# Sending tokens to the experts straight from the store of tokens, with norm and weight applied on arrival

## Chip, cores and metric

One core of a Trainium2 chip runs the whole program in one launch. The metric is the device time in microseconds. TensorE (PE; PEld is its weight load), VectorE (DVE), ScalarE (ACT), GpSimd (POOL) and SyncE (SP) run their own instruction streams, which are ordered by semaphores.

## The reference, cut to what matters

16 images of 128 channels and 32 x 32 places are 16,384 tokens of 128 words, in fp32.

```python
x = x + conv_0(ln_c(x), ...)                     # L0: squeeze, smoothing, 3x3 attention
t = tokens(x)
t = t + ffn_0(ln_t(t), Wg, W1, W2, W3, b3)       # 8 experts of 384, top 2, weights by softmax
x = images(t)
x = x + conv_1(ln_c(x), codebook, bias)          # 7x7 depthwise
t = tokens(x)
t = t + ffn_1(ln_t(t), gate_w, w1, b1, w2, b2)   # 8 experts of 512, top 2, places limited
...
ln_t(v) = (v - mean(v)) / sqrt(var(v) + 1e-5)    # over the 128 words of a token
ffn_0: act = silu(h) * g;  out = sum_e C[e] * (act_e @ W2[e])
```

In the second layer an expert takes at most 2,560 rows; later ones get weight 0.

## The kernel before

The tokens stay in SBUF as `xt`, 128 blocks of 128 tokens (a token a partition, 128 words behind each other). Each layer's routing (`route`) works on one half, 64 blocks: r = 0 and 1 in the first layer, 2 and 3 in the second. It gives each token's first and second place (`slot[:, k, blk]`) and weight. Rows travel through DRAM: GpSimd sends 128 rows with one indirect DMA to their places in `slots_0` (half 0), `slots_1` (half 1) or `slots_cap` (second layer); SP loads them again expert by expert; after the expert GpSimd sends the outcome rows to `results`, at the place that the row's id says; SP loads those in token order and they are added to `xt`. A row has 132 words: the normalised token and its id, 2 x token + k.

The order of work:

- The conv stage (`pipeline`, `visit`) goes through the images in pairs. `route(0)` runs on VectorE after visit 5 and `route(1)` after the last visit.
- Sends of half 0: `first_rows` on GpSimd normalises a block into two rows (L602) and copies the ids (L604); `first_sends` sends them (L613). Three blocks are in flight. They run beside the rest of the conv stage.
- First expert layer, two groups of 136 tiles (`turn_tiles`, a tile is 128 rows of one expert). SP loads a tile (L409), TensorE transposes it (L866), ScalarE copies it out (L1160), TensorE makes h and g (L896, L905), ScalarE silu (L1152), VectorE adds the bias to g (L1567) and multiplies (L1571), TensorE transposes the product (L871), ScalarE copies (L1156), TensorE goes down (L880), VectorE copies the outcome (L1556), GpSimd sends it (L627). All in a software pipeline with two buffers.
- In group 0, VectorE makes half 1's rows behind every second tile (`make_pieces`, L1541, L1543, L1544), and GpSimd sends one of them ahead of each outcome (`piece_out`, L586). In group 1, VectorE adds half 0's results to `xt` chunk by chunk (`chunk_sum`, `add_expert` L1594, times the weight).
- Sums of half 1 (L1594, L1657; ScalarE weighs the second results, L1208; GpSimd adds a bias, L659), the 7x7 conv, the router of the second layer (`router`), which makes rows for the second layer between its own steps, and then the loop that makes the others (`two_pieces`); GpSimd sends 256 times (L586).
- Second expert layer, 40 quads of four tiles: SP loads, TensorE transposes (`quad_up`, L1000), up (L1020), gelu (L1262), down (L1007), VectorE adds the bias (`last_bias`, L1739), GpSimd sends four times (L679). Last the results are added and written out.

Of the kernel before, what the change touches and what calls it, by code (L numbers as in the profile page):

```python
# [104 lines left out]
E8 = 8  # L105
# [16 lines left out]
BESIDE = 2  # L122
TURN4 = 4 * KB
ROUTE_BESIDE = 6
# [3 lines left out]
ROW_W = 132  # L128
NOWHERE = 1 << 20
EARLY_RING = 3  # L130
SENT_FIRST = [len(range(q // 2, GB, EARLY_RING)) if q < 2 * EARLY_RING else 0 for q in range(8)]
# [16 lines left out]
def metaformer(nc, x, se_w1, se_b1, se_w2, se_b2, down_w, gus, moe_wg, moe_w1, moe_w2, moe_w3, moe_b3,  # L148
               codebook, conv_bias, gate_w, ffn_w1, ffn_b1, ffn_w2, ffn_b2, out):
    hid = se_w1.shape[0]  # L150
    with ExitStack() as ctx:
# [14 lines left out]
        xt = arena.take(NBLK, P)  # L166
# [5 lines left out]
        ln_mean = arena.take(NBLK)  # L172
        ln_rstd = arena.take(NBLK)
# [18 lines left out]
        row_id = arena.take(2, NBLK)  # L192
        fill = arena.take(ROW_W)
        piece = arena.take(4, ROW_W)
        piece_slot = arena.take(4)
# [33 lines left out]
        piece_early = arena.take(2, ROW_W)  # L229
# [14 lines left out]
        y_tile = [arena.take(P) for _ in range(RING)]  # L244

# [17 lines left out]
        piece_more = arena.take(4, ROW_W)  # L263
        more_slot = arena.take(4)
# [6 lines left out]
        quad_in = [arena.take(QT, ROW_W) for _ in range(CT // QT)]  # L271
        quad_t = [arena.take(QT * P) for _ in range(2)]
# [4 lines left out]
        fin_t = [arena.take(KB // 2 * P) for _ in range(2)]  # L277
        var_r = arena.take(TURN4)
# [3 lines left out]

        def piece_of(q):
            return (piece[:, q:q + 1, :], piece_slot[:, q:q + 1]) if q < 4 else (piece_more[:, q - 4:q - 3, :], more_slot[:, q - 4:q - 3])

        def sent(r, turn, q):

            if r == 1:
                return SENT_FIRST[q] + turn
            return SENT_FIRST[q] + (GB // 2 if q < 4 else 0) + (r - 2) * (GB // 4) + turn // 2  # L290
# [9 lines left out]
        code_idx = piece[:, 0, 0:8]  # L300
        code_val = piece[:, 0, 8:16]
        tap_w = piece[0:KER * KER, 1, 0:P]
        tap_sign = piece[0:KER * KER, 2, 0:P]
        gus_s = xt[:, 0:8 * KB, :].rearrange("p (j k) c -> p j (k c)", j=8)
        dw_s = xt[:, 64:66, :].rearrange("p a b -> p (a b)")
        w1t = xt[:, 66, :]
        tap_line = xt[:, NBLK - 2 * KB:NBLK - KB, :].rearrange("p a b -> p (a b)")[:, 0:KER * DX].rearrange("p (a b) -> p a b", a=KER)
# [28 lines left out]
        def _(sp):  # L336
# [66 lines left out]

            turns = TILES0 // RING
# [25 lines left out]
            for q in range(2 * EARLY_RING):  # L430
                sp.wait_ge(sem(f"piece_out{q}"), 16 * SENT_FIRST[q])
# [87 lines left out]
        def _(pool):  # L519
# [99 lines left out]
            for n in range(GB):  # L619
                first_sends(n)  # L620
                if n + 2 < GB:
                    first_rows(n + 2)
# [1171 lines left out]
```

## Time and profile before

| | |
|---|---|
| median of 3 runs | 2678.89 us (2672.10 to 2684.72) |
| the profiled execution | 2682.07 us |
| its span | 2680.1 us |
| mean granted clock of TensorE, as a share of full speed | 0.835 |
| instructions | 40926 |

The span goes from the first instruction to the last; the execution's own time is 2.0 us longer. A row of the timeline tells when an instruction began, how long it took, and in brackets how long its engine was idle before it and what ended that. "issue" is time in which the engine waited for nothing that the profile shows; "remote" is a releaser that the profile does not know. Where a row says "x8", eight instructions of the line are taken together.

### The profile page before, as it was taken

The numbers are of one execution on the slowest core, as the hardware profiler recorded it, in microseconds if no ns is written. First come the engines' busy times: TensorE is split into PE (matmuls) and PEld (weight loads), VectorE is DVE, ScalarE is ACT, GpSimd is POOL, SyncE is SP. The second block draws the span as 40 slices with busy tenths as digits, with TensorE's granted clock in tenths as the row PEclk, the third lists the DMA queues.
The fourth block names the chain that finished last, engine by engine and source line by source line (L and its number), as shares of the span: only waits on it lengthen the run. The fifth ranks groups of instructions, "written<-read, shape, count | busy, mean of one in ns | idle before, by whom it ended". The sixth has DMA issues, their size and how long they took to land.

```text
span 2680.1 us, 40926 instructions
## 1 busy us (share of the span) xinstructions
PE 1777.4 (66%) x9815; PEld 1339.0 (50%) x9816; DVE 1220.0 (46%) x4062; ACT 728.3 (27%) x1551; POOL 1081.1 (40%) x1139
## 2 busy tenths in 40 slices
PE   4998886992078878878999995089300000999963
PEld 4777775771055555555666664089200000777742
DVE  4465557645044444444666665824832221000037
ACT  1223231321033323323444443501100000444422
POOL 2000003777845555553333335200366666455530
PEclk8999998996598888889999998599655555999975
DMA  2115455466112222223433442354011100232348
GB/s 97 56 48 96 91 93 106 96 122 163 41 49 52 51 52 53 52 53 82 99 90 87 97 97 68 108 116 95 25 49 45 35 8 17 65 90 81 90 138 270
DMA packets 273187, 215.94 MB, mean 81 GB/s; under 512 B 65377, under 2 KB 249462, under 8 KB 272842
## 3 DMA queue, kind: packets, MB, share of 16 engines
q1 hardware_dynamic: 208842, 147.30, 24.3%
q0 software_dynamic: 30464, 55.50, 6.6%
q10 hardware_dynamic: 33792, 12.06, 1.8%
q8 instruction: 43, 0.70, 0.1%
q14 instruction: 46, 0.38, 0.0%
HBM read 109.67 MB, written 104.17 MB: 80 GB/s over the span
## 4 chain that ended last, share of the span: by engine, by line
PE 42%; issue 24%; DVE 9%; DMA 8%; POOL 5%; another core or an unknown queue 5%; DVEq 3%; ACT 3%; SPq 2%; POOLq 0%; ACTq 0%
PE zp L1007 5%; PE tp L1020 5%; PE zp L716 5%; PE tp L905 4%; PE tp L880 4%; PE tp L896 3%; PE zp L871 3%; DMA slots<-arena 3%; POOL slots L613 3%; DMA out<-arena 2%; DVE arena L1567 2%; POOL arena L602 2%; PE tp L798 1%; PE gp L813 1%
## 5 line engine op out<-in xcount | busy, mean ns | idle before, releaser
L627 POOL DMA_INDIRECT results<-arena x272 | 265.8, 977 | 478.2 <-DVE arena L1556 347.3
L1567 DVE TENSOR_TENSOR arena<-tp,arena 128x384 f32<-128x384 f32 x272 | 151.9, 558 | 489.2 <-PE tp L905 307.4
L586 POOL DMA_INDIRECT slots_cap<-arena x256 | 250.7, 979 | 272.0 <-DVE arena L1544 191.7
L880 PE MATMUL tp<-arena 128*128 x1632 | 247.4, 290 | 87.7 <-ACT arena L1156 78.8
L880 PEld LDWEIGHTS tp<-arena 128*128 128x128 f32 x1632 | 215.8, 201 | 142.1 <-issue 138.6
L716 PE MATMUL zp<-arena 128*128 128x256 f32 x1024 | 245.1, 393 | 30.0 <-ACT arena L1061 29.5
L602 POOL TENSOR_SCALAR arena<-arena 128x256 f32<-128x256 f32 x64 | 80.7, 1260 | 454.3 <-DVE arena L1501 422.3
L1000 PE MATMUL gp<-arena 128*128 128x128 f32 x160 | 25.0, 279 | 335.4 <-DMA arena<-slots_cap 335.4
L1156 ACT ACTIVATE arena<-zp 128x384 f32<-128x384 f32 x272 | 133.8, 492 | 400.3 <-PE zp L871 262.0
L896 PE MATMUL tp<-arena 128*128 x544 | 234.9, 515 | 4.1 <-ACT arena L1160 3.5
L905 PE MATMUL tp<-arena 128*128 x544 | 236.3, 518 | 0.0
L716 PEld LDWEIGHTS zp<-arena 128*128 128x128 f32 x1024 | 197.5, 196 | 63.3 <-ACT arena L1061 31.5
L679 POOL DMA_INDIRECT results<-arena x160 | 155.7, 973 | 159.4 <-DVE arena L1739 120.0
L1000 PEld LDWEIGHTS gp<-arena 128*128 128x128 f32 x160 | 20.7, 145 | 358.2 <-issue 358.2
L871 PE MATMUL zp<-arena 128*128 128x128 f32 x816 | 154.5, 300 | 38.1 <-DVE arena L1571 32.4
L1541 DVE TENSOR_SCALAR arena<-arena 128x256 f32 (+1 forms) x192 | 81.8, 426 | 206.3 <-issue 116.4
L1571 DVE TENSOR_TENSOR arena<-arena 128x384 f32<-128x384 f32 x272 | 152.3, 560 | 15.4 <-ACT arena L1152 7.0
L1007 PEld LDWEIGHTS zp<-arena 128*128 128x128 f32 x1280 | 148.9, 191 | 18.8 <-issue 18.8
L1739 DVE TENSOR_TENSOR arena<-zp,arena 128x512 f32<-128x512 f32 x40 | 27.7, 692 | 282.9 <-PE zp L1007 276.4
L1262 ACT ACTIVATE arena<-tp,arena 128x512 f32<-128x512 f32 x160 | 110.2, 689 | 160.9 <-PE tp L1020 154.4
L1020 PE MATMUL tp<-arena 128*128 128x512 f32 x320 | 152.8, 601 | 0.8 <-ACT arena L1255 0.8
L896 PEld LDWEIGHTS tp<-arena 128*128 128x128 f32 x544 | 107.9, 202 | 89.2 <-issue 31.9
(250 smaller groups left out, 3300.7 us busy)
## 6 DMA issues: line engine op xcount, KB each, us to landing
arena<-results SPq DMA_DIRECT2D x48, 512.0 KB, 5.6
slots<-arena SPq DMA_DIRECT2D x8, 2244.0 KB, 17.9
arena<-slots SPq DMA_DIRECT2D x272, 66.0 KB
arena<-taps SPq DMA_DIRECT2D x64, 224.0 KB, 4.7
slots_cap<-arena SPq DMA_DIRECT2D x16, 660.0 KB
arena<-slots_cap SPq DMA_DIRECT2D x40, 264.0 KB
arena<-in_x SPq DMA_DIRECT2D x8, 1024.0 KB, 5.8
arena<-arena SPq DMA_DIRECT2D x128, 64.0 KB
```

The source lines that it names most:

```text
L586: g.indirect_dma_start(slots[min(r, 2)], bass.IndirectOffsetOnAxis(ap=place.bitcast(U32), axis=0), row[:, 0, :], None, bounds_check=slots[ ...
L627: g.indirect_dma_start(results, bass.IndirectOffsetOnAxis(ap=tile_in[q][:, P:P + 1].bitcast(U32), axis=0), y_tile[q], None, bounds_check=2 ...
L679: g.indirect_dma_start(results, bass.IndirectOffsetOnAxis(ap=quad_in[m][:, q, P:P + 1].bitcast(U32), axis=0), y_quad[u][:, q, :], None, bo ...
L716: t.matmul(dst, wg[:, j, k, :], xs[c][:, :, k, 0:P], start=(k == 0), stop=False)
L871: m = t.transpose(zp[u][:, P * c:P * c + P], act_h[u][:, P * c:P * c + P], ident)
L880: m = t.matmul(tp[1][:, 512 * u + F0:512 * u + F0 + P], act_t[u][:, c, :], m2_s[:, bass.ds(e, 1), c, :], start=(c == 0), stop=(c == FC0 - 1))
L896: t.matmul(tp[0][:, 512 * u:512 * u + F0], tok_t[u], m1_s[:, bass.ds(e[2] * F0, F0)], start=True, stop=True).then_inc(sem("h_done"), 1)
L905: t.matmul(tp[1][:, 512 * u:512 * u + F0], tok_t[u], m3_s[:, bass.ds(e[2] * F0, F0)], start=True, stop=True).then_inc(sem("g_done"), 1)
L1007: m = t.matmul(zp[u][:, P * q:P * q + P], hid_t[u][:, c, P * q:P * q + P], fw2[s][:, c, :], start=(c == 0), stop=(c == FC1 - 1))
L1020: t.matmul(tp[c // 2][:, 512 * (c % 2):512 * (c % 2) + 512], fw1[s][:, P * c:P * c + P], quad_t[u], start=True, stop=True).then_inc(sem("h ...
L1567: v.tensor_tensor(act_g[u], tp[1][:, 512 * u:512 * u + F0], b3_s[:, bass.ds(e * F0, F0)], ALU.add).then_inc(sem("g_biased"), 1)
L1571: v.tensor_tensor(act_h[u], act_h[u], act_g[u], ALU.mult).then_inc(sem("act_ready"), 1)
```

## The change

A token's block is now 134 words from the next. Behind the 128 words stand the id, 1 / deviation, -mean / deviation, the first place, the first weight, and the second weight less the first. These words are filled by the conv visits, `route` and `router`. GpSimd sends the 134 words of each block straight from the store, twice, for all four halves; up to eight sends are in flight. Nothing makes rows any more, on GpSimd or VectorE.

On arrival: ScalarE normalises a tile into `tok_n` two tiles ahead, and TensorE transposes that. VectorE compares the place in the row with the place where it lies (`flag`); if they differ it is the token's second row. From that come the weight (`row_weight`) and the address in `results` (`row_at`), and VectorE scales the outcome instead of copying it. In the second layer VectorE normalises quads (`quad_norm`), two ahead. Results of the first layer come weighed, so `add_expert` is one plain addition for all blocks of a chunk, and ScalarE weighs nothing. The store is now named `rows` and `xt` is its first 128 words of each block.

```diff
-ROW_W = 132
+ROW_W = P + 6
+ID, RSTD, SHIFT, SLOT0, W0, DW = range(P, ROW_W)
-EARLY_RING = 3
+SENDS_AHEAD = 8
...
-        xt = arena.take(NBLK, P)
+        rows = arena.take(NBLK, ROW_W)
+        xt = rows[:, :, 0:P]
...
@@ SP @@
+            def all_sent(stages):
+                for j in range(SENDS_AHEAD):
+                    sp.wait_ge(sem(f"sent{j}"), 16 * stages * (2 * GB // SENDS_AHEAD))
-            for q in range(2 * EARLY_RING):
-                sp.wait_ge(sem(f"piece_out{q}"), 16 * SENT_FIRST[q])
+            all_sent(1)
             repeat(sp, 0, turns, lambda turn: load_tiles(0, turn))
...
@@ GpSimd @@
-            first_rows(0)
-            first_rows(1)
             for n in range(GB):
-                first_sends(n)
-                if n + 2 < GB:
-                    first_rows(n + 2)
+                for k in range(2):
+                    send(0, n, k)
...
+            def send(r, n, k):
+                m, j = min(r, 2), 2 * GB * r + 2 * n + k
+                blk = GB * (r % 2) + n
+                if j >= SENDS_AHEAD:
+                    pool.wait_ge(sem(f"sent{j % SENDS_AHEAD}"), 16 * (j // SENDS_AHEAD))
+                g.indirect_dma_start(slots[m], bass.IndirectOffsetOnAxis(ap=slot[:, k, blk:blk + 1].bitcast(U32), axis=0),
+                                     rows[:, blk, :], None, bounds_check=slots[m].shape[0] - 1, oob_is_err=False
+                                     ).then_inc(sem(f"sent{j % SENDS_AHEAD}"), 16)
...
-            with pool.Fori(0, 2 * GB // RING) as turn:
+            for turn in range(2 * GB // RING):
                 for q in range(RING):
-                    piece_out(1, RING // 4 * turn + q // 4, q % 4)
+                    send(1, RING // 2 * turn + q // 2, q % 2)
                     result_out(turn, q)
...
             for r in (2, 3):
-                with pool.Fori(0, GB // 4) as turn:
-                    for q in range(8):
-                        piece_out(r, 2 * turn + q // 4, q)
+                pool.wait_ge(sem("slots_ready"), r + 1)
+                for n in range(GB):
+                    for k in range(2):
+                        send(r, n, k)
...
@@ ScalarE @@
+            def tok_n_out(g, turn, q):
+                act.wait_ge(sem(f"tile_in{q}"), 16 * (g * turns + turn + 1))
+                A(tok_n[q % 2], tile_in[q][:, 0:P], ACT.Identity, bias=tile_in[q][:, SHIFT:SHIFT + 1],
+                  scale=tile_in[q][:, RSTD:RSTD + 1]).then_inc(sem("tok_n_ready"), 1)
                     hidden_out(T, u)
+                    if not (last and q >= RING - 2):
+                        tok_n_out(g, turn + (q + 2) // RING, (q + 2) % RING)
...
@@ VectorE: conv visit, behind the statistics @@
+                    o.step(v.tensor_copy(rows[:, blks, ID], row_id[:, blks]))
+                    o.link(v.scalar_tensor_tensor(out=rows[:, blks, SHIFT], in0=mean_f, scalar=-1.0, in1=rows[:, blks, RSTD],
+                                                  op0=ALU.mult, op1=ALU.mult))
@@ route, r < 2 @@
+                            o.link(v.tensor_copy(rows[:, half, SLOT0], pick))
+                            dve.wait_ge(sem("weighed"), r + 1)
+                            o.step(v.tensor_copy(rows[:, half, W0], weight[:, 0, half]))
+                            o.step(v.tensor_tensor(rows[:, half, DW], weight[:, 1, half], weight[:, 0, half], ALU.subtract))
...
+            def flag(g, turn, q):
+                n = RING * turn + q
+                dve.wait_ge(sem(f"tile_in{q}"), 16 * (g * turns + turn + 1))
+                v.tensor_tensor(second[:, q:q + 1], tile_in[q][:, SLOT0:SLOT0 + 1], own[:, bass.ds(n, 1)], ALU.not_equal
+                                ).then_inc(sem("flagged"), 1)
+            def row_weight(T, q):
+                dve.wait_ge(sem("flagged"), T + 1)
+                v.scalar_tensor_tensor(out=y_w[:, q:q + 1], in0=tile_in[q][:, DW:DW + 1], scalar=second[:, q:q + 1],
+                                       in1=tile_in[q][:, W0:W0 + 1], op0=ALU.mult, op1=ALU.add).then_inc(sem("w_own"), 1)
...
-                v.tensor_copy(y_tile[q], tp[1][:, 512 * u + F0:512 * u + F0 + P]).then_inc(sem("y_ready"), 1)
+                v.tensor_tensor(row_at[:, q:q + 1].bitcast(I32), tile_in[q][:, ID:ID + 1], second[:, q:q + 1], ALU.add)
+                dve.wait_ge(sem("w_own"), T + 1)
+                v.tensor_scalar(y_tile[q], tp[1][:, 512 * u + F0:512 * u + F0 + P], y_w[:, q:q + 1], None, ALU.mult
+                                ).then_inc(sem("y_ready"), 1)
...
                                     ).then_inc(sem("g_biased"), 1)
+                    flag(g, turn, q)
...
                     v.tensor_tensor(act_h[u], act_h[u], act_g[u], ALU.mult).then_inc(sem("act_ready"), 1)
+                    row_weight(T, q)
-                    if pieces and q % 2:
-                        make_pieces(1, RING // 4 * turn + q // 4, q // 2 % 2)
...
+                at = xt[:, bass.ds(place[u].shape[1] * n, place[u].shape[1]), :]
+                return v.tensor_tensor(at, at, place[u][:, :, which, :], ALU.add)
...
             router(0)
             router(1)
             route(2)
-            router(2, beside=True)
-            router(3, beside=True)
-            made = BESIDE * 2
-            route(3, lambda j: two_pieces(2, made + j, j % 2))
...
+            router(2)
+            router(3)
+            route(3)
...
+            def quad_norm(pair, n):
+                Q, m, u = 2 * per * pair + n, n % per, n % 2
+                dve.wait_ge(sem(f"quad_in{m}"), 16 * (2 * pair + n // per + 1))
+                v.tensor_tensor(quad_second[:, m, :], quad_in[m][:, :, SLOT0], own[:, bass.ds(QT * Q, QT)], ALU.not_equal
+                                ).then_inc(sem("quad_flagged"), 1)
...
+                for q in range(QT):
+                    last = v.tensor_scalar(quad_n[u][:, q, :], quad_in[m][:, q, 0:P], quad_in[m][:, q, RSTD:RSTD + 1],
+                                           quad_in[m][:, q, SHIFT:SHIFT + 1], ALU.mult, ALU.add)
```

## Rows read from the trace of the kernel before

**Rows 1.** The page, part 1: busy us, share of the span, instructions of each engine.
```profile
PE 1777.4 (66%) x9815; PEld 1339.0 (50%) x9816; DVE 1220.0 (46%) x4062; ACT 728.3 (27%) x1551; POOL 1081.1 (40%) x1139
```

**Rows 2.** Stages: us; busy us PE, PEld, DVE, ACT, POOL; clock; DMA; GB/s.
```profile
442.00:656.00 214.00, 160.82 (x896) 132.20 (x896) 138.26 (x456) 52.89 (x86) 161.54 (x181) 0.87 0.58 125
656.00:735.00 79.00, 0.45 (x1) 0.18 (x1) 0.00 (x0) 0.08 (x1) 68.09 (x77) 0.50 0.13 38
735.00:1245.00 510.00, 407.67 (x1903) 280.48 (x1903) 213.99 (x600) 154.78 (x409) 261.04 (x264) 0.90 0.22 53
1245.00:1655.00 410.00, 370.51 (x1904) 251.15 (x1904) 267.54 (x920) 187.61 (x472) 132.67 (x136) 0.99 0.39 90
1655.00:1747.00 92.00, 0.18 (x1) 0.18 (x2) 71.70 (x216) 44.73 (x128) 34.26 (x17) 0.50 0.35 101
...
1899.00:2273.00 374.00, 3.78 (x4) 1.18 (x4) 126.64 (x537) 0.40 (x2) 250.72 (x256) 0.50 0.10 29
2273.00:2590.00 317.00, 301.60 (x1760) 220.77 (x1760) 27.70 (x40) 133.74 (x203) 155.74 (x160) 0.97 0.29 79
```

**Rows 3.** Waits of the whole span: engine, line, releaser: us, times, longest.
```profile
PE gp L1000 <- DMA arena<-slots_cap: 335.4, 1, 335.4
...
PE gp L866 <- DMA arena<-slots: 91.9, 3, 90.3
...
POOL slots_cap L586 <- DVE arena L1544: 191.7, 20, 157.6
...
DVE arena L1567 <- remote: 122.7, 28, 6.1
```

**Rows 4.** Timeline: start us, us, engine, line, operation, [idle before <-releaser].
```profile
442.18 1.23 POOL L602 TENSOR_SCALAR arena<-arena 128x256 f32<-128x256 f32 x1 [422.30 <-DVE arena L1501]
...
655.75 0.20 DVE L1501 CAST arena<-arena 128x64 int32<-128x64 f32 x1
...
730.16 0.97 POOL L613 DMA_INDIRECT slots<-arena  x1 [0.30 <-issue]
...
738.73 0.56 DVE L1567 TENSOR_TENSOR arena<-tp,arena 128x384 f32<-128x384 f32 x1 [82.78 <-PE tp L905]
```

**Rows 5.** Timeline of group 0, 757 to 768.
```profile
757.40 0.16 DVE L1543 COPY arena<-arena 128x2 int32<-128x2 int32 x1
...
757.47 0.16 DVE L1544 COPY arena<-arena 128x2 int32<-128x2 int32 x1
...
758.07 0.97 POOL L627 DMA_INDIRECT results<-arena  x1 [3.88 <-DVE arena L1544]
...
758.96 0.56 DVE L1571 TENSOR_TENSOR arena<-arena 128x384 f32<-128x384 f32 x1
...
764.51 0.97 POOL L586 DMA_INDIRECT slots<-arena  x1 [0.31 <-issue]
...
767.04 0.56 DVE L1567 TENSOR_TENSOR arena<-tp,arena 128x384 f32<-128x384 f32 x1 [4.10 <-remote]
```

**Rows 6.** Timeline of the router and the second layer's sends.
```profile
1898.71 0.20 DVE L1523 CAST arena<-arena 128x64 int32<-128x64 f32 x1
...
1906.60 1.00 POOL L586 DMA_INDIRECT slots_cap<-arena  x1 [157.55 <-DVE arena L1544]
...
1938.74 1.91 PE L837 MATMUL gp<-arena 128*128 128x512 f32 x2
...
1940.69 0.47 DVE L1474 TENSOR_TENSOR_SCAN arena<-arena,gp 128x64 f32<-128x64 f32 x2 [2.39 <-PE gp L837]
...
2270.81 0.97 POOL L586 DMA_INDIRECT slots_cap<-arena  x1 [0.30 <-issue]
```

**Rows 7.** Timeline of the second-half sums.
```profile
1676.99 2.19 DVE L1594 SCALAR_TENSOR_TENSOR arena<-arena 128x128 f32 x8
...
1679.30 1.23 DVE L1657 TENSOR_TENSOR arena<-arena 128x1024 f32 x1
...
1691.76 3.93 DVE L1594 SCALAR_TENSOR_TENSOR arena<-arena 128x128 f32 x8
```

More of the change, by code:

```diff
@@ L191, in metaformer @@
         weight = arena.take(2, NBLK)
-        row_id = arena.take(2, NBLK)
+        row_id = arena.take(NBLK)
+        own = arena.take(max(TILES0, E8 * CT))
         fill = arena.take(ROW_W)
-        piece = arena.take(4, ROW_W)
-        piece_slot = arena.take(4)
         routing = arena.at
@@ L244, in metaformer @@
         y_tile = [arena.take(P) for _ in range(RING)]
+        tok_n = [arena.take(P) for _ in range(2)]
+        second = arena.take(RING)
+        y_w = arena.take(RING)
+        row_at = arena.take(RING)
         mean_2, rstd_2 = arena.take(2 * KB), arena.take(2 * KB)
@@ L271, in metaformer @@
         quad_in = [arena.take(QT, ROW_W) for _ in range(CT // QT)]
+        quad_n = [arena.take(QT, P) for _ in range(2)]
+        quad_second = arena.take(CT // QT, QT)
+        quad_at = arena.take(CT // QT, QT)
         quad_t = [arena.take(QT * P) for _ in range(2)]
@@ L1524, in route @@
                         if k == 0:
-                            o.link(last)
+                            o.step(last)
+                            o.link(v.tensor_copy(rows[:, half, SLOT0], best))
                         else:
@@ L1589, in add_expert @@
             def add_expert(n, u, which, place):
-                blocks = place[u].shape[1]
-                for k in range(blocks):
-                    at = flat(xt[:, bass.ds(blocks * n + k, 1), :])
-                    last = v.scalar_tensor_tensor(out=at, in0=place[u][:, k, which, :],
-                                                  scalar=weight[:, which, bass.ds(blocks * n + k, 1)],
-                                                  in1=at, op0=ALU.mult, op1=ALU.add)
-                return last
+                at = xt[:, bass.ds(place[u].shape[1] * n, place[u].shape[1]), :]
+                return v.tensor_tensor(at, at, place[u][:, :, which, :], ALU.add)
             def scales(o, mean, rstd, blocks, begin, end, chunks):
@@ L1681, in _, with router @@
             dve.wait_ge(sem("x3_ready"), C // 4)
[L1683 to L1690 removed]
+            def router(turn):
+                o = Order(dve, sem("dve_router"), turn, 6 + STAT_LINKS + RSQRT_LINKS)
@@ L1741, in last_bias @@
                                     ).then_inc(sem("yq_ready"), 1)
-            repeat(dve, 0, E8 // 2, last_bias)
+            quad_norm(0, 0)
+            quad_norm(0, 1)
+            last_bias(0, False)
+            with dve.Fori(1, E8 // 2 - 1) as pair:
+                last_bias(pair, False)
+            last_bias(E8 // 2 - 1, True)
             def final_sum(turn, j):
```

210 lines of the change are left out of this document (67 added, 143 removed).

## The prediction

> **What bounds the kernel now.** I read the busy shares first, then the busy time by stage, the waits of the whole span, and last the instructions of three places. The shares say that no engine is full on average: TensorE is busy for two thirds of the span and VectorE for less than half [rows 1]. So what counts is the stages and what ends each.
>
> By stage [rows 2] there are four kinds. Where TensorE works almost without a break, it is the bound: group 1 of the first expert layer (370.51 of 410 us) and the second expert layer (301.60 of 317). The conv stage before the first experts (442 to 656) has TensorE busy for 160.82 of 214 us. Two stretches have TensorE idle and GpSimd at work: 656 to 735 (one matmul in 79 us, GpSimd 68.09 us) and 1899 to 2273 (four matmuls in 374 us, GpSimd 250.72 us in 256 instructions). Group 0 lies between: the same 136 tiles as group 1, but 510 us where group 1 takes 410. The list of waits says the same: TensorE's two longest waits are for rows in DRAM, 90.3 us before group 0 and 335.4 us before the second layer [rows 3]. The change is aimed at both.
>
> **Part 1: the sends of half 0 (656 to 735).** Now GpSimd makes each pair of rows itself, and then sends them. It begins at 442.18 and its last send ends at 730.16 + 0.97 = 731.13 [rows 4]: 289 us for 64 blocks, 4.51 us a block. The change takes the row making away. A send issued right behind another costs 0.97 + 0.30 = 1.27 us as the last one did [rows 4], so a block costs 2.54 us and the stage 64 x 2.54 = 163 us, which ends at 442 + 163 = 605. With some waits for landing places I put it at 625. What is late next is VectorE: its routing of half 1 ends at 655.75 + 0.20 = 655.95 [rows 4], and the first tile's bias add is behind that on the same engine. TensorE, the loads by SP and the tile transposes can go ahead of it. The route has four short copies more for each half and the visits two each; of these only those of the last visit and of the second route are on the path, some ten by 0.16 us (the short copy in [rows 5]), 2 us. First bias add at 658 in place of 738.73: **-80**. Bounds: nothing beyond -83, as VectorE isn't free sooner; 0 if the sends keep 4.51 us a block.
>
> GpSimd's fill of the filter buffer and its wait for half 1's slots stand behind these sends, so they come earlier too and hold nobody.
>
> **Part 2: the tiles (both groups).** ScalarE gets one activation of 128x128 per tile: 0.35 us by the second-sum stage (44.73 us for 128) [rows 2]. It was idle for (410 - 187.61) / 136 = 1.6 us per tile in group 1, and the work is for two tiles ahead: nothing. If this cover were gone it would be 0.35 x 272 = 95 us. VectorE gets four operations: a flag (128x1) between bias and product, a weight behind the product, an address and a scaling in place of a copy; and loses the pieces of half 1. The flag alone stands between bias and product, and TensorE's next transposes wait for the product. Two short copies one behind the other start 0.07 us apart, at 757.40 and 757.47, though each is shown as 0.16 us [rows 5]. By the spacing, 0.07 x 272 = **+19**. The other three lie behind the product, where VectorE has time (group 1: 267.54 of 410 busy). Bounds: nothing, if the flag is issued while the bias add drains; and all four small ones at full length, 4 x 0.16 x 272 = 174. I take the spacing, because instruction follows instruction there in just that way. In group 1 the addition of results becomes one instruction for four; VectorE is not the bound, so nothing.
>
> **Part 3: group 0's sends stay.** GpSimd still issues one send and one result per tile. The trace shows what this does: 28 times VectorE waits for a result of TensorE, 122.7 us in all, though TensorE's matmuls had been issued [rows 3]. One such case: GpSimd issues six indirect transfers in a row from 758.07 to 764.51, and VectorE goes on at 767.04, after 4.10 us, some 2.5 us behind the start of the last one [rows 5]. All 28 lie in group 0, none in group 1, where results go out singly. TensorE's own work on a tile is 370.51 / 136 = 2.7 us by group 1 [rows 2], and two transfers take 2 x 1.27 = 2.54; so GpSimd issues almost without a pause with or without pieces, and I leave group 0 as it is: **0**.
>
> **Part 4: the second-half sums (1655 to 1747).** A chunk is now eight scaled adds (2.19 us) and one wide add (1.23 us) [rows 7]; then two wide adds, 2.46 us. 8 chunks by 0.96 us: **-8**. Beside GpSimd's bias adds the same eight take 3.93 us [rows 7], so a chunk there may gain nothing or 1.5 us: bounds 0 and -12.  ScalarE's weighing goes too, hidden behind VectorE already.
>
> **Part 5: the router and the sends of the second layer (1899 to 2273).** The slots of half 0 are known at 1898.71 + 0.20; the first send is at 1906.60, because VectorE first does statistics and the pieces; the last ends at 2270.81 + 0.97 = 2271.78 [rows 6]. From first to last, 365 us for 256 sends; at 1.27 us that would be 325, so 40 us are pauses for pieces, which the waits list as GpSimd waiting for VectorE (191.7 us, of which 157.6 are the wait before the first) [rows 3, 6]. After the change GpSimd waits only for slots and for the send eight before. Half 1's ranking is read at 1940.69 [rows 6], long before the 128th send (1900 + 163 = 2063). So the end is 1900 + 325 = 2225, 46 earlier; two to three of it go to the new normalising of the first quad before TensorE starts: **-43**. Bounds: -46; and -6 if the 40 us of pauses are the landing of rows and not the pieces (a piece is only remade when its send has landed). The value is near the first: most sends stand 1.27 us apart, so landing isn't the pace. The Trainium skill's "SBUF — State Buffer", in its box on the "DVE blocks DMA" trap, says that VectorE's fast copies lock GpSimd out of writing descriptors; by it the removed pieces would have been such a cause and the sum would take -46. No row here separates that from landing.
>
> **Part 6: the second layer and the end.** The new work per quad on VectorE is four 128x128 scalings and two short ones. A 128x384 product takes 0.56 us [rows 5], so under 4 x 0.56 + 0.32 = 2.6 us; VectorE has (317 - 27.70) / 40 = 7.2 us free per quad [rows 2], and works two quads ahead: **0**. Rows of 134 words instead of 132 make each load 1.5% larger, hidden.
>
> **Sum.** -80 + 19 + 0 - 8 - 43 = -112. The profiled execution took 2682.07 us, 3.2 above the median 2678.89: 2682.07 - 112 = **2570**.
>
> **Rivals.**
> (a) Group 0's hold-ups go. They might come from VectorE's piece making that is removed, or from the pile of six that its waits build: group 1's 136 single transfers show none. Group 0 then goes as group 1: 510 - 410 = 100 us less, 2470. Against it: without pieces GpSimd is no less busy.
> (b) The hold-ups come to the conv stage. Its sends now stand 1.27 us apart for 163 us, as in group 0. Group 0 lost 100 us over 264 x 1.27 = 335 us of issuing, 0.30 us for each; 163 x 0.30 = 49 us on the path: 2619. Against it: in the midst of sends the two matmuls that end at 1938.74 + 1.91 = 1940.65 are read by VectorE at 1940.69, at once [rows 6]. The Trainium skill's "SBUF — State Buffer", section "Who interferes with whom", says that DMA never contends with a compute engine; by it (b) and (c) would not occur and 2570 would stand. The 4.10 us of [rows 5] do not look so, and where the two differ the measurement decides.
> (c) The other side: the conv stage stands still for as long as the sends run. TensorE's results arrive only when a run of sends has landed; in group 0 the run ends by itself as results stop, in the conv stage nothing stops it, for all 128 sends are ready at 442. Then up to 163 us are lost: 2570 + 163 = 2733. Slower than before begins where more than 112 of the 163 us are lost.
> (d) The small operations count in full: 174 in place of 19, 2725; half of it 2648. For it: the tile's cycle runs over VectorE (bias, product, transposes). Against it: VectorE waits for TensorE in most tiles.
> (e) The change does not speed up the sends, which pause for landing with eight in flight as with pieces: -6 in place of -43, 2607; this lies in the forecast's own range.
>
> **How the numbers follow.** About 0.5% (13 us) is what a measurement of this kernel can tell from no change: within it is 2665 to 2692. Forecast with (e), own range 2535 to 2610: 0.38. (a) 0.16. (b) 0.16. (c) 0.13, of which 0.12 slower and 0.01 same. (d) 0.10: 0.05 faster, 0.03 same, 0.02 slower. Others 0.07: 0.02, 0.02, 0.03. Faster 0.77, same 0.06, slower 0.17. The range 2455 to 2690 takes in (a), (b) and most of (d), and leaves out (c) and some of the rest, under 0.2.
>
> **What would show it.** Right: the first bias add at about 658 with no TensorE gap in front; conv stage as long as before; 256 sends 1.27 us apart from 1900 less the 80 to 110 us won before; VectorE's group 0 waits unchanged in number. Wrong: TensorE's conv stage longer with VectorE or ScalarE waiting for results that were issued (b, c); group 0 near 410 us (a); tile steps in group 1 longer than now, 410 / 136 = 3.0 us, by over 0.2 (d); pauses in the last 256 sends (e).

## The result, and the profile after

The changed kernel takes 2758.86 us in the median of ten runs, before 2676.81; the ratio is 1.030, 95% interval 1.026 to 1.033. It is slower by 3%. One of the ten ran at a granted clock of 0.544 and took 3526.59 us; the ratio leaves it out. The prediction said 2570, with 0.17 for slower. The profiled execution took 2773.49 us, its span 2771.6 against 2680.1.

Cut at the same events in both traces, the 91.5 us fall like this (starts of the rows named; the end of a send is its start and its length):

| stretch | before | after | difference | forecast |
|---|---|---|---|---|
| start to first bias add of the tiles | 738.73 | 806.04 | +67.3 | -80 |
| to the last product of group 1 | 911.4 | 965.0 | +53.6 | +19 |
| to the slots of half 0, second layer | 248.6 | 234.0 | -14.6 | -8 |
| to the end of the last send | 373.1 | 332.7 | -40.3 | -46 |
| to the first bias add of the second layer | 20.6 | 32.1 | +11.5 | +3 |
| to its last bias add | 286.1 | 301.0 | +14.9 | 0 |
| to the end | 101.6 | 100.8 | -0.8 | 0 |

The page after, the row of busy time and the row of a queue that brings instructions (packets, MB, share of 16 engines; 46 packets before):

```profile
PE 1837.7 (66%) x9815; PEld 1342.5 (48%) x9816; DVE 1200.5 (43%) x4418; ACT 815.4 (29%) x1759; POOL 988.6 (36%) x1009
...
q14 instruction: 84, 0.69, 0.1%
```

The stages after, in the columns of [rows 2]:

```profile
431.00:601.00 170.00, 35.79 (x108) 22.96 (x109) 28.75 (x112) 7.06 (x9) 125.15 (x128) 0.53 0.18 59
601.00:650.00 49.00, 41.32 (x202) 29.50 (x202) 14.29 (x39) 11.61 (x23) 0.00 (x0) 0.81 0.08 19
650.00:802.00 152.00, 106.16 (x589) 88.16 (x587) 91.69 (x319) 34.72 (x56) 1.17 (x1) 0.86 0.72 129
802.00:1312.00 510.00, 411.11 (x1899) 270.06 (x1899) 220.47 (x814) 207.85 (x543) 259.01 (x263) 0.92 0.22 53
1312.00:1776.00 464.00, 400.05 (x1910) 260.72 (x1910) 293.82 (x1236) 237.01 (x608) 134.38 (x139) 0.94 0.38 81
```

The first row is the fault. While GpSimd issues its 128 sends, TensorE gets through 108 of the 896 matmuls of the conv stage [rows 2], and 53 of these begin in the first 20 us, up to 451. It makes the others up behind the sends. The timeline in the midst of it:

```profile
482.21 0.37 PE L723 MATMUL gp<-arena 128*128 128x128 f32 x1 [2.43 <-issue]
482.56 0.97 POOL L582 DMA_INDIRECT slots<-arena  x1 [0.30 <-issue]
...
483.84 0.97 POOL L582 DMA_INDIRECT slots<-arena  x1 [0.30 <-DMA slots<-arena]
485.01 0.58 PE L682 MATMUL zp<-arena 128*128 128x256 f32 x1 [2.43 <-issue]
...
487.81 0.58 PE L682 MATMUL zp<-arena 128*128 128x256 f32 x1 [2.22 <-issue]
...
490.61 0.58 PE L682 MATMUL zp<-arena 128*128 128x256 f32 x1 [2.22 <-issue]
...
594.86 0.97 POOL L582 DMA_INDIRECT slots<-arena  x1 [0.30 <-issue]
...
609.69 2.19 PE L682 MATMUL zp<-arena 128*128 128x256 f32 x3 [0.60 <-issue]
...
611.10 0.38 ACT L1027 ACTIVATE arena<-zp 128x256 f32<-128x256 f32 x1 [85.15 <-remote]
...
806.04 0.56 DVE L1536 TENSOR_TENSOR arena<-tp,arena 128x384 f32<-128x384 f32 x1 [9.54 <-PE tp L871]
```

One matmul begins every 2.80 us, with nothing shown that it waits for ("issue"), and the sends stand 1.28 us apart beside it. This is called the hold below. It outlasts the sends: the last is issued at 594.86, three matmuls follow each other closely again at 609.69, and ScalarE, idle for 85.15 us, works again at 611.10.

The trace of before had shown a sign of this, and the prediction read it as something else. This is VectorE and GpSimd in the last sends of the kernel before:

```profile
1974.28 0.41 DVE L1541 TENSOR_SCALAR arena<-arena 128x256 f32 x1 [7.53 <-issue]
1974.97 0.17 DVE L1543 COPY arena<-arena 128x2 int32 x1 [0.28 <-issue]
1975.74 0.17 DVE L1544 COPY arena<-arena 128x2 int32 x1 [0.60 <-issue]
...
1976.81 0.97 POOL L586 DMA_INDIRECT slots_cap<-arena  x1 [3.69 <-DVE arena L1544]
```

The pause of GpSimd is put down to VectorE. But VectorE itself had been idle for 7.53 us with nothing to wait for that the profile shows, and its next two instructions came 0.69 and 0.77 us apart, where a little later the same three begin within 0.40 us (1977.51 to 1977.91). That looks like the hold. How much of the 7.53 us was instead a wait for its row buffers to be sent isn't separated.

### The profile page after: what moved, and what is told of

Read it like the earlier page. It is cut to its first block, busy times and chain, and to the rows that moved or that the text cites. A ratio compares the mean times of both kernels' runs of the same rounds, so it can differ in the third digit from the quotient of the medians.

```text
span 2771.6 us, 39627 instructions
## 1 busy us (share of the span) xinstructions
PE 1837.7 (66%) x9815; PEld 1342.5 (48%) x9816; DVE 1200.5 (43%) x4418; ACT 815.4 (29%) x1759; POOL 988.6 (36%) x1009
## 4 chain that ended last, share of the span: by engine, by line
PE 42%; issue 18%; another core or an unknown queue 12%; DVE 10%; ACT 7%; DMA 6%; DVEq 2%; SPq 1%; ACTq 0%; POOL 0%; POOLq 0%
PE zp L682 7%; PE zp L973 5%; PE tp L846 5%; PE zp L837 3%; PE tp L871 3%; PE tp L986 3%; PE gp L832 3%; ACT arena L1118 2%; DMA out<-arena 2%; PE tp L862 2%; ACT arena L1131 2%; PE gp L779 2%; PE tp L764 2%; PE gp L782 1%
## 5 line engine op out<-in xcount | busy, mean ns | idle before, releaser
L582 POOL DMA_INDIRECT slots<-arena x256 | 253.6, 990 | 490.4 <-DVE arena L1466 412.9
L682 PE MATMUL zp<-arena 128*128 128x256 f32 x1024 | 254.6, 399 | 90.1 <-issue 59.6
L846 PE MATMUL tp<-arena 128*128 x1632 | 262.3, 299 | 0.1
L862 PE MATMUL tp<-arena 128*128 x544 | 238.6, 523 | 3.4 <-issue 1.7
L871 PE MATMUL tp<-arena 128*128 x544 | 239.7, 525 | 0.0
L966 PE MATMUL gp<-arena 128*128 128x128 f32 x160 | 27.1, 293 | 283.5 <-issue 276.7
L832 PEld LDWEIGHTS gp<-arena 128*128 128x128 f32 x272 | 40.2, 148 | 294.9 <-ACT arena L1131 194.1
L832 PE MATMUL gp<-arena 128*128 128x128 f32 x272 | 90.5, 333 | 137.1 <-ACT arena L1131 111.1
L966 PEld LDWEIGHTS gp<-arena 128*128 128x128 f32 x160 | 17.6, 144 | 317.3 <-issue 279.9
L837 PE MATMUL zp<-arena 128*128 128x128 f32 x816 | 146.0, 290 | 37.2 <-DVE arena L1541 34.4
```

The source lines that it names most:

```text
L582: g.indirect_dma_start(slots[m], bass.IndirectOffsetOnAxis(ap=slot[:, k, blk:blk + 1].bitcast(U32), axis=0), rows[:, blk, :], None, bounds ...
L682: t.matmul(dst, wg[:, j, k, :], xs[c][:, :, k, 0:P], start=(k == 0), stop=False)
L832: t.transpose(gp[0][:, 0:P], tok_n[q % 2], ident).then_inc(sem("tok_t_done"), 1)
L837: m = t.transpose(zp[u][:, P * c:P * c + P], act_h[u][:, P * c:P * c + P], ident)
L846: m = t.matmul(tp[1][:, 512 * u + F0:512 * u + F0 + P], act_t[u][:, c, :], m2_s[:, bass.ds(e, 1), c, :], start=(c == 0), stop=(c == FC0 - 1))
L862: t.matmul(tp[0][:, 512 * u:512 * u + F0], tok_t[u], m1_s[:, bass.ds(e[2] * F0, F0)], start=True, stop=True).then_inc(sem("h_done"), 1)
```

## What holds the conv stage

Three theories: the spacing of the sends (without a gap they hold all engines), the number in flight, and the source (the transfers read the store that the engines work on). The first pair of runs is meant to change the spacing alone and the number alone ("..." in an edit stands for lines left out, such as the scratch words).

```diff
 # pace_first
...
                     send(0, n, k)
+                    for rest in range(2):
+                        g.memset(pause, 0.0).then_inc(sem("rested"), 1)
+                        pool.wait_ge(sem("rested"), 2 * (2 * n + k) + rest + 1)
 # in_flight_2
-SENDS_AHEAD = 8
+SENDS_AHEAD = 2
```

> The changed kernel, but GpSimd clears 256 scratch words twice behind each send of half 0, so that the sends stand about 1.9 us apart in place of 1.27. Theory pace (sends without a gap hold all engines): the conv stage runs as if there were no sends; they end about 431 + 128 x 1.9 = 675, the first bias add at about 680 in place of 805.91, the time about 2759 - 125 = 2634. Theories in-flight and source (it is the eight sends in flight, or that the transfers read the store itself): TensorE still gets one matmul in 2.8 us while the sends run, which is now longer, and the first bias add is not before 800; time 2750 to 2830.

> The changed kernel with two sends in flight in place of eight, in all four halves. Theory in-flight: the conv stage runs free, first bias add at about 660, time near 2620. Theory pace: what counts is the spacing that comes out; if two in flight still stand 1.3 to 1.4 us apart the conv stage is held as before (first bias add about 806), and only if the wait for the landing spreads them to 1.6 us or more is it free. Theory source: held in either case.

pace_first: the spacing came out wider than planned, 2.53 us in the mean (750.31 - 429.16, over 127). The conv stage ran free: the slots of half 1 were written at 640.73 (after: 796.30). The first bias add followed the late last send, at 759.63, and the time was 2689.99 in place of the 2634 expected, ratio to before 1.008 (1.004 to 1.012). in_flight_2: free as well, slots at 640.61, but the two in flight also spread the sends, to 2.22 us, so that by itself it does not tell spacing from number. Ratio 1.018 (1.016 to 1.020). It won 85 us up to the first bias add (720.69) and lost 66 in the second layer: from slots to the last send it took 399 us in place of 333.

The source is told apart in the kernel before, which sends from small buffers, and the moving of rows by sends that move none.

```diff
 # ids_only, on the kernel before
-                g.tensor_scalar(rows[:, :, 0:P], xt[:, n:n + 1, :].to_broadcast([P, 2, P]),
-                                ln_mean[:, n:n + 1], ln_rstd[:, n:n + 1], ALU.subtract, ALU.mult)
 # sends_nowhere, on the changed kernel
...
+            pool.wait_ge(sem("lg_ready"), 1)
+            for j in range(64):
+                if j >= SENDS_AHEAD:
+                    pool.wait_ge(sem(f"sent{j % SENDS_AHEAD}"), 16 * (j // SENDS_AHEAD))
+                g.indirect_dma_start(slots[0], bass.IndirectOffsetOnAxis(ap=nowhere.bitcast(U32), axis=0),
+                                     fill, None, bounds_check=slots[0].shape[0] - 1, oob_is_err=False
+                                     ).then_inc(sem(f"sent{j % SENDS_AHEAD}"), 16)
             pool.wait_ge(sem("slots_ready"), 1)
```

> The kernel before, leaving out the normalising of half 0's rows on GpSimd (these rows carry their ids but not their tokens); the id copies stay, so a send comes about every 1.45 us, out of the small row buffers, six in flight. Theory source: the conv stage isn't held, since nothing reads the store; route of half 1 ends about 656 as before. Theory pace: held, partly or wholly: route of half 1 ends 50 to 150 us later than 655.95.

> The changed kernel with 64 sends more in the early conv stage (behind the first visit's logits), whose places all lie outside the target, so that no row is moved; eight in flight, one behind the other. It tells the issuing from the moving. Theory pace, if issuing alone does it: TensorE gets one matmul per 2.8 us for some 80 us there and the whole is 70 to 80 us longer than the changed kernel. If the moved rows (or the reading of the store) do it: TensorE's work there is as in the changed kernel, within 5 us.

ids_only, in the stretch of its 128 sends (mean spacing 1.41 us, six in flight, nothing read from the store):

```profile
444.00:625.00 181.00, 52.60 (x195) 37.92 (x195) 30.83 (x116) 16.57 (x26) 139.21 (x190) 0.57 0.17 54
```

195 matmuls in 181 us where before had 896 in 214: held. Its route of half 1 ends at 794.61 + 0.20 = 794.81, 139 us behind [rows 4]; the time is 2730.52 for a kernel that does less. So the source theory falls, and the kernel before ran free here because GpSimd made rows between its sends, 2.24 us apart in the mean ((730.16 - 445.05) / 127).

sends_nowhere did not run where it was meant to: GpSimd waited for the filling of the slots until 428.33, so the 64 sends stood directly ahead of the true ones. They tell as much there:

```profile
427.00:450.00 23.00, 11.24 (x59) 9.67 (x59) 20.48 (x76) 6.04 (x8) 16.79 (x17) 0.67 0.21 68
450.00:510.00 60.00, 12.57 (x25) 6.71 (x24) 5.60 (x30) 1.03 (x1) 45.67 (x48) 0.52 0.02 1
```

From 450 to 510 nothing but sends to nowhere is issued, 1 GB/s moves, and TensorE gets 25 matmuls in 60 us, one in 2.4. Half 1's slots come 79 us later than in the changed kernel (875.24 against 796.30), as expected of the first theory. The time is 2814.32, 55 above the median where 70 to 80 were expected: group 0 took 471 us in this trace and 503 in the changed kernel's. With the same code there it took 462 to 503 us in the traces of this case, so single times are not compared below, but stages. Issuing is enough to hold the engines; no row need move.

How close may they stand? A shorter rest behind each send, one behind each second, and one that isn't waited for:

```diff
 # pace_short (one word, waited for, behind each send)
 # rest_by_block (64 words, waited for, behind each second send)
             for n in range(GB):
                 for k in range(2):
                     send(0, n, k)
+                g.memset(pause, 0.0).then_inc(sem("rested"), 1)
+                pool.wait_ge(sem("rested"), n + 1)
 # spaced (a new word each, not waited for, behind each send)
+                    g.memset(pause[:, 2 * n + k:2 * n + k + 1], 0.0)
```

> The changed kernel with half 0's sends spaced by clearing one word each, about 1.85 us; measures how close sends may stand. 1.41 us held the conv stage for 139 us, 1.95 us and (mean) 2.23 us did not. Theory pace: not held at 1.85; the first bias add at 675 to 690, as 128 x 1.85 = 237 us behind 430 plus the small waits; if held, it comes at 750 or later.

> The version that was 3% faster than before (written-out loop, quads three ahead), with half 0's sends spaced less: one word cleared behind each, a new word each time, and no wait for it, which should give 1.55 to 1.65 us. It brackets the spacing at which the engines are held (1.41 held, 1.90 not). If 1.6 is free: the sends end near 640, the first bias add at about 660 in place of 695, and the time is about 2591 - 35 = 2556. If 1.6 holds even partly: the first bias add at 695 or later, and no gain.

> The version that was 3% faster, but its rest (64 words cleared and waited for) stands behind every second send only, so that the sends of half 0 come 1.28 and 1.95 us apart in turn, 1.6 in the mean. If a mean of 1.6 is free: sends end near 640, first bias add at about 660, time about 2556. If it holds, wholly or partly: first bias add at 695 or later.

| run | allowed in flight | spacing, mean us | longest row of sends under 1.5 us apart | slots of half 1 written | conv stage |
|---|---|---|---|---|---|
| changed kernel | 8 | 1.28 | 122 | 796.30 | held |
| spaced | 8 | 1.40 | 28 | 790.29 | held |
| ids_only | 6 | 1.41 | 46 | 794.61 | held |
| rest_by_block | 8 | 1.67 | 2 | 643.74 | free |
| pace_short | 8 | 2.00 | 1 | 645.01 | free |
| in_flight_2 | 2 | 2.22 | 2 | 640.61 | free |
| pace_first | 8 | 2.53 | 1 | 640.73 | free |

spaced missed its own aim: the clearing that nobody waits for falls into the 0.30 us in which GpSimd is idle between two sends anyhow, and the median spacing stayed at 1.28.

```profile
500.76 0.13 POOL L594 MEMSET arena<- 128x1 f32 x1
501.07 0.97 POOL L583 DMA_INDIRECT slots<-arena  x1 [0.19 <-issue]
```

It was held, as the others up to 1.41 us are. pace_short is free, its first bias add at 695.91, a little behind the 675 to 690 expected; its time is 2647.55. rest_by_block may have eight in flight and reads the store, and its conv stage runs as before:

```profile
430.00:645.00 215.00, 160.37 (x896) 132.76 (x896) 135.57 (x472) 52.87 (x86) 138.93 (x190) 0.87 0.66 139
```

The packets of GpSimd's queue rule out the number. In the changed kernel and in rest_by_block, from 431 to 510 us:

```profile
q0 software_dynamic: 1919, 4.12, 15.6%
```

```profile
q0 software_dynamic: 1343, 2.88, 12.0%
```

A send has 32 packets. In the held kernel the packets of 60 of the 61 sends begun by 510 had moved, in the free one those of 42 of 47. So the held kernel has one or two sends in flight, whatever is allowed, and the free one has more.

So it is the spacing. By the mean the border lies between 1.41 and 1.67 us here. But the mean is a rough measure: what the held runs share is long rows of sends without a longer gap, where the free ones have two at most (half 0's sends in the kernel before: four). How long a row must be wasn't measured. rest_by_block and spaced also hold the two mends of the second layer and of group 1 below (quad_three and unrolled), and differ from one another in the rest alone: 2525.70 (ratio 0.949, 0.946 to 0.951) against 2692.11 (1.008, 1.005 to 1.011). 2556 had been expected of rest_by_block; 20 of the 30 us beyond that lie in group 0 (461 in place of 481 us).

## Group 1 and the second layer

```diff
 # norm_early: ScalarE
                         tok_t_out(T + 1, 1 - u)
+                    if not (last and q >= RING - 2):
+                        tok_n_out(g, turn + (q + 2) // RING, (q + 2) % RING)
                     if not (first and q == 0):
                         act_t_out(T - 1, 1 - u)
                     hidden_out(T, u)
-                    if not (last and q >= RING - 2):
-                        tok_n_out(g, turn + (q + 2) // RING, (q + 2) % RING)
 # quad_three: VectorE
...
-                        quad_norm(pair + (n + 2) // (2 * per), (n + 2) % (2 * per))
+                        quad_norm(pair + (n + 3) // (2 * per), (n + 3) % (2 * per))
 # unrolled: VectorE
...
-            with dve.Fori(1, turns // 2) as turn:
+            for turn in range(1, turns // 2):
                 for u in range(2):
                     turn_tiles(1, 2 * turn + u, False, False, beside=(2 * turn + u, u, turn))
```

> The changed kernel with a quad's normalising on VectorE three quads ahead of its bias add in place of two. Theory (the normalising stands behind the bias add, and TensorE's transposes come 1.88 us after that add may begin, too soon for 0.69 + 1.3 us): the step of a quad falls from 7.83 to 7.45 us, 15 us in all. Rival (the four sends per quad are slowed by VectorE's normalising, or the loads of longer rows): the step stays at 7.83.

The changed kernel in a quad of the second layer:

```profile
2377.48 1.88 PE L986 MATMUL tp<-arena 128*128 128x512 f32 x4
2377.68 0.69 DVE L1703 TENSOR_TENSOR arena<-zp,arena 128x512 f32<-128x512 f32 x1 [5.97 <-PE zp L973]
...
2378.36 1.11 DVE L1688 TENSOR_SCALAR arena<-arena 128x128 f32<-128x128 f32 x4
...
2379.53 0.66 PE L966 MATMUL gp<-arena 128*128 128x128 f32 x4 [0.16 <-DVE arena L1688]
```

TensorE has 1.88 us of work between the matmuls that release the bias add and the transposes of the next quad. VectorE needs the bias add and the normalising in that time, and the transposes wait. Three ahead, the median step falls from 7.83 to 7.45 us, the 39 steps from 301.0 to 286.1: the theory, to the tenth (a step is the time from one bias add of a quad, or one product of a tile, to the next). The other 11.5 us of the second layer stand at its start: the sends before it stand 1.28 us apart for some 330 us, and the hold outlasts them as at 594 to 609. The loads begin 1.3 us behind the last send, as before, but ScalarE still stands idle for over 4 us at a time until 2362:

```profile
2362.42 0.69 ACT L1228 ACTIVATE arena<-tp,arena 128x512 f32<-128x512 f32 x1 [4.21 <-remote]
```

in_flight_2, whose sends come more slowly, has 20.6 us there, as before.

> The changed kernel with ScalarE's normalising of a tile moved from behind the silu to ahead of the copy of the transposed product, where ScalarE waits for TensorE. Theory (in group 1 TensorE's transposes wait for ScalarE's normalising, which ends 0.2 us too late): the median step of group 1 falls from 2.80 to 2.57 to 2.7 us, and from the first to the last product of group 1 it takes 395 to 410 us in place of 447; TensorE's waits for the normalising (111 us) nearly vanish; the whole is 40 to 50 us shorter. Rival (VectorE's four small operations are what lengthens the tiles): group 1 stays at 440 or more.

> The changed kernel with VectorE's loop over group 1 (two turns, 16 tiles, per pass) written out without a loop. Theory code (the pass has grown from 322 to 361 instructions on VectorE and is fetched again at each jump back: in group 1 the trace of the changed kernel has instruction transfers in every pass, that of before none between 1333.6 and 1639): the last step of a pass falls from 6.0 to about 3.8 us and the first two steps behind it from 3.4 and 3.5 to 2.7; group 1 takes 447 - 37 = 410 us. Rival (the step is long because of the sums and the loads of results, not the jump): group 1 stays within 8 us of 447.

Group 1 took 447.1 us from its first to its last product (397.5 before). By place in the pass of 16 tiles, the mean step is 2.80 us in the quiet ones (before: 2.56 to 2.8), and 5.99 in the last of a pass (before: 3.81), with 3.4 and 3.5 in the two behind it (2.66 and 2.57). The last step in the timeline of the changed kernel:

```profile
1480.26 0.56 DVE L1536 TENSOR_TENSOR arena<-tp,arena 128x384 f32<-128x384 f32 x1 [3.83 <-issue]
```

VectorE waits for nothing that the profile shows; it is at the jump back. The queue of instruction transfers, in group 1, of before, of the changed kernel and of unrolled (packets, MB, share):

```profile
q14 instruction: 7, 0.06, 0.1%
```

```profile
q14 instruction: 38, 0.31, 0.2%
```

```profile
q14 instruction: 19, 0.16, 0.1%
```

A pass has grown from 323 to 361 recorded instructions on VectorE, and now instructions are brought in each pass, as they were not before. Written out, they are brought too, but the stalls are gone: the last steps fall to 3.6, the two behind to 2.6 and 2.8, and group 1 to 410.8 us. That is 36 of the 50 us. So it is the jump back of the grown loop; that its length is what brings the transfers is inferred, as no run has a loop of a third length. One run each of quad_three and unrolled took 2711.08 and 2712.25 us.

norm_early was right on the quiet steps and wrong on the whole. They fall from 2.80 to 2.57, but ScalarE now asks for a tile's load sooner than it lands and stands there, ahead of the copy that TensorE needs:

```profile
ACT arena L1131 <- DMA arena<-slots: 50.9, 18, 4.9
```

The sixth step of a turn is 4.9 us in place of 3.5; group 1 takes 452.9 in place of 447.1, no gain (time 2758.94). So the 0.2 us per quiet step are ScalarE's, but nothing is won by moving its work alone.

## Group 0, and the mends together

> Both of the above, and sends of half 0 spaced by one clearing of 64 scratch words on GpSimd each, to about 1.7 us. Theory pace: conv stage free, sends end about 431 + 128 x 1.7 = 649, first bias add at 650 to 670; group 0 as in the changed kernel (about 500), group 1 about 400, second layer's steps 7.45: 2759 - 145 - 45 - 15 = 2554. If 1.7 us is still too close, the first bias add comes at 700 or later and the time is 2600 or more.

> As the kernel with all three mends, and half 1's sends in group 0 wait for the send two before. Theory pace: this spaces transfers in group 0, whose hold-ups get fewer: 450 to 470 us from first to last product in place of 500, time about 2520. If the hold-ups of group 0 come from something else: no difference from the kernel with the three mends, within 8 us.

mended (norm_early, quad_three and a rest of 64 words, waited for, behind each send of half 0) takes 2643.58 in place of 2554, ratio 0.993 (0.991 to 0.995): the rest made 2.02 us in place of 1.7, so the first bias add came at 696.54, and group 1 stayed at 454.7 for the reason just given. mended_two, where half 1's sends also wait for the send two before, takes 2642.89: no difference, and group 0 at 491 us. The wait changed little: in group 0 GpSimd's transfers stand 1.87 us apart in the mean, in mended 1.83, as between send and send there is always a result.

> Written out as above, with the quads normalised three ahead and half 0's sends spaced to 1.95 us, and ScalarE's normalising where the change has it. 2643 (the kernel with the three mends) less 37 of the loop: 2606, and group 1 at 410 us; if the place of ScalarE's normalising is worth something once the loop is gone, this one is slower than the next.

> As the one before, and ScalarE's normalising early. If early normalising gains by 0.2 us per tile: group 1 at 390 to 400 us and time near 2595. If ScalarE then waits for the tile's load instead, as it did 18 times for 50.9 us in the run with early normalising alone: no better than the one before.

mended_b takes 2591.35 (2606 expected), ratio 0.970 (0.966 to 0.974), group 1 411.1 us. mended_c, with ScalarE early, takes 2612.19, 0.977 (0.976 to 0.979), group 1 414.6. Of the two cases in its expectation the second came: no gain. 16 of the 21 us between the two lie in group 0 (481 and 496 us), not in group 1.

Group 0 had stayed as it was, with 24 to 28 steps above 4.5 us in these four runs (before 30). Is that the conv stage's effect?

```diff
 # rest_group, on mended_b (spaced_group: a new word each time, and not waited for)
...
                     send(1, RING // 2 * turn + q // 2, q % 2)
+                    g.memset(pause2, 0.0).then_inc(sem("rested"), 1)
+                    pool.wait_ge(sem("rested"), 2 * GB + RING * turn + q + 1)
                     result_out(turn, q)
```

> The same version with its 1.95 us in half 0, and in group 0 one word cleared behind each of half 1's sends, so that GpSimd's two transfers per tile take about 2.9 us in place of 2.55. Theory pace for group 0's hold-ups: fewer than 24 steps above 4.5 us, group 0 440 to 460 us in place of 481, time near 2560. If the hold-ups there have another cause: group 0 stays at 475 to 500 and the time at 2591, within 10.

> The same version, and in group 0 GpSimd also clears 64 words and waits for that behind each of half 1's sends, so that a send and a result take about 3.2 us together in place of 2.55. If group 0's hold-ups are the conv stage's effect: the steps above 4.5 us fall from 24 to under 10, and group 0 from 481 to 440 to 465 us. If they have another cause: 475 us or more.

spaced_group again spaced nothing (1.84 us in the mean of group 0, mended_b 1.83), and changed nothing: group 0 at 485.7, 2600.77 us. With rest_group, group 0 falls from 480.6 to 434.8 us and the steps above 4.5 us from 24 to 2. This wait of the changed kernel's group 0,

```profile
DVE arena L1536 <- remote: 100.1, 24, 4.7
```

has no row in its list of waits (mended_b had 15 such, 64.6 us). The time is 2542.58, ratio 0.955 (0.953 to 0.957). GpSimd's transfers stand closer in the mean than in mended_b, 1.65 us, but in rows of at most three under 1.5 us, where mended_b has rows of up to eight. So GpSimd makes more pauses, and the tiles go faster. Pauses end the hold-ups of [rows 3] as they end the hold of the conv stage; that the two are one effect is concluded from this.

> The changed kernel with all that helped: half 0's rest behind every second send, half 1's rest behind each send, quads normalised three ahead, group 1 written out. The two rests act in different stages, so their gains should add: first bias add near 657, group 0 about 435 us in place of 461, so 2526 - 26 = 2500 us, ratio to before near 0.939. If hold-ups of group 0 come back, 2520 or more.

2498.83 us, ratio 0.939 (0.937 to 0.941), where 2500 was expected: the two rests add. Its conv stage and group 0:

```profile
430.00:657.00 227.00, 162.75 (x901) 134.11 (x902) 135.74 (x472) 54.22 (x90) 143.36 (x195) 0.85 0.65 135
657.00:1110.00 453.00, 384.23 (x1916) 250.39 (x1915) 221.28 (x821) 224.53 (x552) 276.75 (x390) 0.98 0.26 63
```

## Why the prediction was wrong, step by step

- **Part 1, the sends of half 0, -80 measured +67.3.** The step that failed is "What is late next is VectorE: its routing of half 1 ends at 655.75 + 0.20 = 655.95": it let the conv stage run as before beside sends 1.27 us apart. The sends did end in 163 us as worked out (432.01 to 595.83). But the conv stage stood for nearly all of that time: first bias add at 806, not 658. Rival (c) named the place and had 0.13; by it part 1 would have been +83. That its time, 2733, lies near 2758.86 is in part luck, as it didn't have the 50 us that the tiles and the second layer's quads cost beyond the forecast. Its mechanism was off: it is not results that wait for landing, since sends to nowhere do it too and the other engines' instructions come apart. Its check "nothing stops it, for all 128 sends are ready at 442" was right.
- **The evidence against (b) and (c)** was one result read at once at 1940.69 [rows 6]. Sends had then stood 1.27 to 1.34 us apart only since 1931.44, behind a gap of 2.04 us, and in the changed kernel TensorE still ran freely for the first 20 us of the sends. So that row could not tell. What the profile calls "issue" on VectorE at 1974 was the counter-evidence, a few rows on.
- **The rule by which 2570 would stand.** The Trainium skill, "SBUF — State Buffer", section "Who interferes with whom", says that DMA never contends with a compute engine. The trace does not bear out what the prediction drew from it: the first bias add came at 806, 148 us later than forecast. sends_nowhere shows that moved data are not needed for the hold, so the rule about data may stand; the engines were held by GpSimd's issuing.
- **Part 2, +19 measured +53.6 with part 3 in it**, 49.6 of them in group 1. The flag's spacing was a small matter: norm_early's quiet steps, with the flag, are 2.57 us as before. Two things were missing: the stall at VectorE's jump back, which came with the longer pass (36 us), and ScalarE's work was costed by its idle time (1.6 us per tile), not by when TensorE asks for it.
- **Part 3, 0 measured +4.** Right in the sum, but by luck: with the same code group 0 took 462 to 503 us. The cause that the text left open is now known, runs of transfers without a pause. Rival (a) was wrong on its cause (removed pieces), and its 100 us were too much: rests give 46 us on mended_b and 26 on rest_by_block.
- **Part 4, -8 measured -14.6**, second conv and the router's begin included. 14.1 of it lie ahead of the first matmul of that conv, so in the sums: two chunks take 14.4 us in place of 18.1. The term was too small, and so was its bound of -12.
- **Part 5, -43 measured -40.3 + 11.5.** The sends come 1.28 us apart as worked out, so the pauses were for pieces, and (e) falls. But the hold behind them was paid at the start of the second layer. The sentence on the Trainium skill's "SBUF — State Buffer", box on the "DVE blocks DMA" trap, was to explain GpSimd's pauses by VectorE's copies; the rows at 1974 to 1977 show VectorE idle for 7.53 us ahead of them, so in that pause it was not VectorE's copies that stopped GpSimd.
- **Part 6, 0 measured +14.9.** "works two quads ahead" counted VectorE's free time per quad (7.2 us), where the order on VectorE left 1.88 us. Right would have been three ahead.

## What to carry to other kernels

- A long row of GpSimd's indirect transfers without a pause cost the other engines most of their time here, from 20 us into it until some 15 us behind it. Break the row with work on GpSimd that is waited for (beside the conv stage one clearing of 64 words behind every second send was enough), and look for "issue" and "remote" idle time on other engines while such a run lasts.
- Idle time of an engine is no cover by itself: ask between which two instructions of the engine that bounds the stage the new work has to be done.
- Where a loop's body grows, look at the instruction transfers inside the loop, and at the idle time at its jump back.

## What the runs showed of the hardware that was not expected

- With transfers 1.28 us apart, instructions of the other engines start at multiples of 0.70 us: between 460 and 594 a matmul of this kernel each 2.80 us (44 of 47; the others 2.10 and 3.50), VectorE's mostly each 0.7 or 1.4, though from 526 to 529 it ran freely. What is shared there isn't shown by any run.
- The sends that held the engines were all but moved: one or two in flight, of eight allowed.
- A clearing of one word on GpSimd that isn't waited for adds nothing to the median spacing of its sends (1.28 us with and without; the mean rose from 1.28 to 1.40).
- A pass of 323 recorded instructions on VectorE was not brought again in each pass, one of 361 was.
